# Gated cross attention with an FP4 feed-forward: a weight load moved between queues, narrower constant products at the start, other slots for four kinds of small work, and another order in the tail

## The chip, the cores and the metric

The kernel runs on one core of a Trainium2 chip. The metric is the device time of one execution in microseconds (us). Three runs of the kernel before gave a median of 556.83 us, from 555.89 to 567.92. All views shown here come from one further, profiled execution.

## The reference, cut to what matters

Eight batches of 100 query rows (width 128) attend to 1444 context rows (width 64) with 16 heads of 64 channels; the result is gated and added to `x`, and a gated feed-forward network whose operands are rounded to FP4 in blocks of 16 follows.

```python
def attention(q, kv):                       # q (8,100,128), kv (8,1444,64)
    qh, kh, vh = heads(q @ Wq), heads(kv @ Wk), heads(kv @ Wv)   # 16 heads of 64
    attn = softmax(qh @ kh.T * 64 ** -0.5)
    return merge(attn @ vh) @ Wo + bo
def fp4(x):                                 # blocks of 16 along the last axis
    scale = max(max(|x|) / 6, 1e-12)
    return GRID[searchsorted(MID, |x / scale|)] * sign(x) * scale
def ffn(x):
    gate, up = fp4(x) @ fp4(w_gate).T, fp4(x) @ fp4(w_up).T      # 352 wide
    return fp4(silu(gate) * up) @ fp4(w_down).T
x = x + tanh(g_xattn) * attention(layernorm(x), ctx)
x = x + tanh(g_ffn) * ffn(layernorm(x))
```

## The kernel before, in words

**Groups and slots.** The work is cut into 16 groups: group g is batch g // 2 and one half (8) of its heads, so 800 query-head rows. Query and key weights are multiplied together once (`head_products`, L834), so that a score is the product of a projected query (`q_hh`, `q_ls`, a high and a low part) and the raw context (`k_hl`, `k_h1`). A group has 24 slots. Slot s computes 400 columns of scores against one chunk of about 120 context rows (12 chunks, two halves), which are two matmuls (L874, L875); ScalarE turns them into `probs` (L715). Every two chunks and half, `attn_pair` (L877) multiplies four blocks of `probs` with the context (L891). The sum of the exponentials is gathered over chunks by VectorE in `acc_v` (L1044) and by GpSimd in `acc_p` (L562); `SUM_V` and `SUM_P` say who adds which chunk, and `LAST_SUM_V`, `LAST_SUM_P` say it for the last group.

**Row maxima ahead of time.** The softmax needs a maximum for each query row before the group starts. While group g runs, the scores of group g+1 are computed in 21 products (7 tiles of rows by 3 parts of the context, L803), each reduced by VectorE (L1022). VectorE then reduces the maxima once more (L1055), TensorE transposes them (`shift`, L806), and VectorE writes them into `q_ls` (L1026), which the first score of the next group reads. The tables `MAX_SLOTS` and, for group 0, `FIRST_MAX_SLOTS` give how many of these products stand in which slot.

**The ring.** All products other than scores and `attn` go through four PSUM banks, used in the order of `number_ring` (L135). TensorE waits before each use until the bank's last content has been read, so a late reader stops TensorE four uses later. The order of all work of every engine is written out by slot; nothing is reordered at run time.

**The start.** SyncE's queue issues `x` (L430), two halves of `ctxT` (L433, L434), the second half of the key and query weights (L437, L438) and then the rest. ScalarE's queue issues the first half of the query weights (L673) and the first half of the key weights in two pieces (L674, L675). TensorE multiplies a constant (`keep_warm`, L844: the identity with a column of ones spread over 512 columns; one such product is two MATMUL records in the profile) twice at the start, then works off `START`: the transposed input (L786), the head products `A` (L841), the queries (L783), twelve maxima products in the order of `FIRST_MAX`, `vo` (L762) and the first `shift`. `START_WARM` puts constant products in between: 2 ahead of the first maxima product, 3 ahead of the fourth (maxima 1), 2 ahead of the first score. VectorE splits the queries (`split_q`, L1004) after the third maxima reduction; the fourth maxima product takes the bank that this split reads.

**FP4 of the weights.** Gate, up and down weights stand side by side in a tile 1120 wide and are rounded once, by a chain of nine operations (`fp4`, L373: links 0 to 8) that wait for one another. Links 3 and 7 run on GpSimd, the others on VectorE. `W_LINK_SLOTS` gives (group, slot) of a link on VectorE, where it stands last in its slot; `W_POOL_AT` gives (group, chunk) on GpSimd. Six transposes of the result (`wT`, L763 to L771) stand in group 2 (`W_SLOTS`), and the first use is in group 3.

**Group 2 and the even groups after it.** GpSimd there computes the second layer norm's factors, adds a chunk, issues a DMA that subtracts for the low part of the keys (`split_k`, L570), and adds two chunks. VectorE meanwhile rounds `z` with links of the same `fp4`; its link 1 (L387) stands in slot 18, ahead of the reduction of the maxima (L1055) of slot 19.

**The tail** (`finish` of every engine, `FINISH`). After the last group TensorE does `proj` 0, the sums, `proj` 1 (L817, L810, L817). VectorE scales eight heads by the reciprocal sums and adds them in two chains (`last_heads`, L949), takes turns between the banks of `proj` 0 and `proj` 1, then normalizes, rounds, and after the gate and up products (L823) computes the sigmoid: ScalarE the exponential (L663) and a copy of the gate (L664), VectorE the addition of one (L413), the reciprocal in two halves (L976), and the product (L420). Nine links round the result; three transposes (L827), two copies (L669, L671), three products (L831, two records each) and the last addition (L1033) end the work. TensorE multiplies constants meanwhile: `WARM[1]` = 6 before `zT`, `WARM[2]` = 6 before `hT`.

Of the kernel before, what the change touches and what calls it, by code (L numbers as in the profile page):

```python
# [24 lines left out]
ALU = mybir.AluOpType  # L25
# [3 lines left out]
B, N, D = 8, 100, 128  # L29
# [3 lines left out]
F = 352  # L33
# [21 lines left out]
LAST_SUM_V, LAST_SUM_P = [0, 3, 6, 9, 10, 11], [1, 2, 4, 5, 7, 8]  # L55
# [17 lines left out]
W_SLOTS = {(2, slot): ('wT', i) for i, slot in enumerate((5, 13, 16, 17, 18, 21))}  # L73
# [21 lines left out]
FIRST_SLOTS = {0: [("first", 12), ("first", 13)], 1: [("first", 14), ("first", 15)], 2: [("first", 16), ("first", 17)], 3: [("first", 18), ("vo", 2)], 4: [("first", 19), ("first", 20)], 5: [("vo", 3), ("late", 0)], 6: [("q", 0)]}  # L95
# [106 lines left out]
def xattn_ffn(nc, x, ctx_in, g_xattn, g_ffn, Wo, bo, w_gate, w_up, w_down, ctxT_in, WqT, WkT, WvT, out):  # L202
    with ExitStack() as es:
# [112 lines left out]
        last_done = [sem(f"last_done{k}") for k in range(2)]  # L316

# [106 lines left out]
        def _(sp):  # L424
# [7 lines left out]
            load_x(0, 0)  # L432
            sp.dma_start(ctxT[:, 0:KC[1]], ctxT_in[0, :, 0:KC[1]]).then_inc(first_ctx, 16)  # L433
# [166 lines left out]
        def _(act):  # L600
# [34 lines left out]
            def ring_use(t, key):  # L635
# [26 lines left out]
                elif kind == "gate":  # L662
                    act.activation(e_gate[0:N, :], src[0:N, 0:F], ACT.Exp, scale=-1.0)  # L663
# [10 lines left out]
            act.dma_start(wkT[0:C, 0:4, 0, :], WkT[0:C, 0:4, :]).then_inc(qk_in[0], 16)  # L674
# [69 lines left out]
        def _(pe):  # L744
            pe.wait_ge(consts_set, 5)

            def ring_use(t, key):
# [76 lines left out]
                elif kind == "hT":  # L824
                    pe.wait_ge(hq4, LINKS * (t.down_batch() + 1))
# [18 lines left out]
            def keep_warm(times, dst):  # L844

                for _ in range(times):
                    pe.matmul(dst, ident[:, :], ones[:, 0:1].to_broadcast([128, 512]), start=True, stop=True)  # L847
# [8 lines left out]
            keep_warm(START_WARM[("score", 0)], attn[:, 0, :])  # L856

# [71 lines left out]
        def _(dve):  # L929
# [19 lines left out]
            def last_heads(t):  # L949
# [3 lines left out]
                for i in range(4):  # L953
                    for k in range(2):
                        bank, n = t.ring(("proj", k))
                        h = 4 * k + i
                        if i == 0:
                            dve.wait_ge(ring_full[bank], n)
                        else:
                            dve.wait_ge(last_done[k], i)  # L960
                        part = ring[0:N, bank, i * D:(i + 1) * D]
                        if i == 0 and k == 1:
                            op = dve.tensor_scalar(head_out[0:N, 0, :], part, rsum[0:N, h:h + 1], None, ALU.mult)
                        else:
                            chain = (y[0:N, par, :], head_out[0:N, 0, :])[k]
                            op = dve.scalar_tensor_tensor(out=chain, in0=part, scalar=rsum[0:N, h:h + 1], in1=chain, op0=ALU.mult, op1=ALU.add)
                        op.then_inc(last_done[k] if i < 3 else ring_free[bank], 1)
# [3 lines left out]
            def sigmoid(t, half):  # L971

                if half == 0:
                    dve.wait_ge(hid_done, 3 * t.batch() - 2)
# [61 lines left out]
            def add(t, c):  # L1036
# [4 lines left out]
                else:  # L1041
                    dve.wait_ge(sum_v, t.count(ADDS_V, i - 1))
# [53 lines left out]
            def group(t):  # L1096
                even = t.g % 2 == 0
                for slot in range(SLOTS):
# [9 lines left out]
                    c = (slot - ADD_LAG) // 2  # L1108
# [80 lines left out]
```

## Time and profile before

| | |
|---|---|
| median of three runs | 556.83 us |
| the profiled execution | 556.95 us |
| its span in the profile | 555.1 us |
| TensorE matmul busy | 536.5 us (97%) |
| VectorE, ScalarE, GpSimd busy | 79%, 56%, 52% |
| chain that ended last, by engine | TensorE 90%, VectorE 5%, issue 1%, ScalarE 1%, DMA 1% |

Times in the views count from the start of the span, and the execution is 1.85 us longer than its span. A row gives the start, the duration, the engine and line, the operation, what it writes and reads, a count, and in brackets how long its engine stood idle before it and what ended that. An x3 row merges three instructions into one stretch. The ends of matmuls are modelled, so a short stall inside a busy stretch doesn't show as idle time; a stall shows better in the chain of waits.

### The profile page before, as it was taken

What the parts mean: (1) busy time and instruction counts of PE and PEld (TensorE: products, weight loads), DVE (VectorE), ACT (ScalarE), POOL (GpSimd) and SP (SyncE); (2) the same over time, 40 slices, a digit from 0 to 9 for tenths busy, and PEclk for the clock granted to TensorE, in tenths of its full rate; (3) what the DMA queues carried; (4) which work ended last, traced back from release to release, by engine and by line L of the source; (5) the groups of instructions that cost most, each with busy time, mean ns of one, the idle gap of its engine ahead of it and who ended that gap; (6) DMA issues with size and microseconds to landing.
All of it is one profiled execution on the core that took longest, in us unless ns stands there. A gap on an engine that the chain in (4) does not pass through costs nothing.

```text
span 555.1 us, 8219 instructions
## 1 busy us (share of the span) xinstructions
PE 536.5 (97%) x2765; PEld 321.5 (58%) x2765; DVE 436.3 (79%) x752; ACT 313.1 (56%) x723; POOL 286.2 (52%) x264
## 2 busy tenths in 40 slices
PE   7989899989999999999999999999999999999985
PEld 4555565656566565656566565756556565745542
DVE  3668878788787978889787978789786978787565
ACT  3266546756567645665567745665567645545511
POOL 3109085573826565383826565393826566283800
PEclk9999999999999999999999999999999999999998
DMA  9402000030001100120011100120000100000000
GB/s 200 94 2 54 1 1 17 16 54 2 1 27 36 27 1 1 36 54 0 2 29 34 27 1 2 36 53 1 1 28 5 28 2 0 5 0 1 2 4 4
DMA packets 10017, 12.28 MB, mean 22 GB/s; under 512 B 4144, under 2 KB 7736, under 8 KB 9976
## 3 DMA queue, kind: packets, MB, share of 16 engines
q1 hardware_dynamic: 8728, 8.79, 6.5%
q0 software_dynamic: 560, 2.59, 3.2%
q10 hardware_dynamic: 688, 0.39, 0.3%
q8 instruction: 22, 0.36, 0.3%
q14 instruction: 19, 0.16, 0.1%
HBM read 11.35 MB, written 0.41 MB: 21 GB/s over the span
## 4 chain that ended last, share of the span: by engine, by line
PE 90%; DVE 5%; issue 1%; ACT 1%; DMA 1%; ACTq 0%; POOL 0%; DVEq 0%
PE attn L891 28%; PE scores L874 19%; PE ring L803 13%; PE scores L875 12%; PE ring L817 5%; PE ring L810 4%; PE ring L783 3%; DVE max L1022 2%; PE ring L823 2%; PE attn L847 1%; PE ring L831 1%; PE ring L806 1%; DMA wkT<-in_WkT 1%; PE ring L827 0%; DVE acc_v L1044 0%
## 5 line engine op out<-in xcount | busy, mean ns | idle before, releaser
L715 ACT ACTIVATE probs<-scores 120x400 f32<-120x400 f32 (+1 forms) x384 | 185.3, 505 | 158.8 <-PE scores L875 156.3
L1022 DVE TENSOR_REDUCE max<-ring 116x1 f32<-116x482 f32 (+2 forms) x336 | 203.8, 652 | 63.8 <-PE ring L803 62.2
L562 POOL TENSOR_TENSOR acc_p<-acc_p,probs 120x800 f32<-120x800 f32 x79 | 153.2, 1940 | 66.7 <-ACT probs L715 61.6
L891 PE MATMUL attn<-probs,ctx_n 120*64 120x400 f32 (+1 forms) x768 | 171.1, 524 | 0.2 <-ACT probs L715 0.2
L874 PE MATMUL scores<-q_hh,k_hl 128*120 128x400 f32 (+1 forms) x384 | 154.4, 402 | 0.8 <-DVE q_ls L1026 0.7
L874 PEld LDWEIGHTS scores<-q_hh,k_hl 128*120 128x120 f32 (+1 forms) x384 | 69.6, 181 | 126.2 <-ACT probs L715 90.3
L875 PE MATMUL scores<-q_ls,k_h 71*120 71x400 f32 (+1 forms) x384 | 133.0, 346 | 0.0
L803 PE MATMUL ring<-k_hl,q_hh 128*116 128x482 f32 (+2 forms) x336 | 112.2, 404 | 1.3 <-ACT q_hh L608 0.8
L875 PEld LDWEIGHTS scores<-q_ls,k_h 71*120 71x120 f32 (+1 forms) x384 | 70.3, 183 | 4.0 <-issue 0.2
L891 PEld LDWEIGHTS attn<-probs,ctx_n 120*64 120x64 f32 (+1 forms) x768 | 38.0, 134 | 52.7 <-issue 32.3
L803 PEld LDWEIGHTS ring<-k_hl,q_hh 128*116 128x116 f32 (+1 forms) x336 | 58.4, 178 | 11.2 <-DVE max L1022 3.0
L631 ACT ACTIVATE head_out<-ring,rsum 100x128 f32<-100x128 f32 x120 | 37.6, 367 | 30.7 <-PE ring L817 29.0
L1044 DVE TENSOR_TENSOR acc_v<-acc_v,probs 120x800 f32<-120x800 f32 x48 | 48.9, 1019 | 4.9 <-ACT probs L715 4.2
L501 POOL TENSOR_TENSOR stats<-stats,eps 100x1 f32<-100x1 f32 x16 | 3.0, 190 | 85.6 <-DVE stats L984 85.6
L521 POOL TENSOR_TENSOR head_out<-head_out 100x512 f32<-100x512 f32 (+2 forms) x45 | 43.4, 964 | 2.4
L562 POOL TENSOR_TENSOR acc_p<-probs 121x800 f32<-121x800 f32 x16 | 30.2, 1885 | 19.3 <-ACT probs L715 19.2
L608 ACT ACTIVATE q_hh<-ring 64x400 fp32r<-64x400 f32 x64 | 31.9, 498 | 10.9 <-PE ring L783 9.7
L817 PE MATMUL ring<-vo,attn_sb 128*100 128x128 f32 x256 | 33.3, 273 | 0.0
L817 PEld LDWEIGHTS ring<-vo,attn_sb 128*100 128x100 f32 x256 | 30.7, 166 | 1.6 <-issue 0.7
L413 POOL TENSOR_TENSOR e_gate<-e_gate,ones 100x352 f32<-100x352 f32 x7 | 6.7, 964 | 47.8 <-ACT gate L664 47.8
L810 PEld LDWEIGHTS ring<-ones,acc_v 121*100 121x100 f32 x256 | 25.0, 168 | 0.4
L1004 DVE TENSOR_TENSOR q_ls<-ring,q_hh 64x400 fp32r<-64x400 f32 x32 | 18.3, 571 | 7.3 <-ACT q_hh L608 6.1
(128 smaller groups left out, 477.9 us busy)
## 6 DMA issues: line engine op xcount, KB each, us to landing
ctx_n<-in_ctx SPq DMA_DIRECT2D x8, 360.0 KB
ctxT<-in_ctxT SPq DMA_DIRECT2D x7, 361.0 KB, 4.0
k_hl<-in_ctxT POOLq DMA_DIRECT2D x7, 361.0 KB, 4.8
wvT<-in_WvT SPq DMA_DIRECT2D x2, 256.0 KB, 5.0
wo<-in_L_xattn_Wo SPq DMA_DIRECT2D x1, 512.0 KB, 6.2
x_in<-in_x SPq DMA_DIRECT2D x8, 50.0 KB
out<-y_out SPq DMA_DIRECT2D x8, 50.0 KB
ctxT<-in_ctxT SPq DMA_DIRECT2D x2, 180.5 KB, 4.4
```

Of the source, the lines that this page charges most:

```text
L521: pool.tensor_tensor(head_out[0:N, 0:n, :], head_out[0:N, 0:n, :], head_out[0:N, n:2 * n, :], ALU.add).then_inc(head_done, 1)
L562: pool.tensor_tensor(acc_p[0:r, t.g % 2, :], left, probs[0:r, c % PROBS, :], ALU.add).then_inc(sum_p, 1)
L631: op = act.activation(head_out[0:N, h, :], ring[0:N, bank, i * D:(i + 1) * D], ACT.Copy, scale=rsum[0:N, h:h + 1])
L715: act.activation(probs[0:r, c % PROBS, k * HALF:(k + 1) * HALF], scores[0:r, slot % SCORE_BANKS, 0:HALF], ACT.Exp).then_inc(probs_full, 1)
L803: mm = pe.matmul(dst[0:rows, 0:b - a], q_hh[:, (t.g + 1) % 2, tile * TROWS:tile * TROWS + rows], k_hl[par][:, a:b], start=True, stop=True)
L810: mm = pe.matmul(dst[0:N, h:h + 1], acc_v[0:CROWS[0], (t.g + 1) % 2, h * N:(h + 1) * N], ones[0:CROWS[0], 0:1], start=True, stop=True)
L817: mm = pe.matmul(dst[0:N, i * D:(i + 1) * D], attn_sb[:, h * N:(h + 1) * N], vo[:, HG * ((t.g + 1) % 2) + 2 * i + k, :], start=True, stop= ...
L874: pe.matmul(dst, k_hl[par][:, a:a + r], q_hh[:, half, cols], start=True, stop=False)
L875: pe.matmul(dst, k_h1[par][0:C + TILES, a:a + r], q_ls[0:C + TILES, half, cols], start=False, stop=True).then_inc(scores_full, 1)
L891: mm = pe.matmul(attn[64 * i:64 * i + C, k, 0:HALF], ctx_n[0:r, par, c, :], probs[0:r, c % PROBS, k * HALF:(k + 1) * HALF], start=(j == 0) ...
L1022: dve.tensor_reduce(max3[0:rows, tile, part:part + 1], src[0:rows, 0:MAXC[part + 1] - MAXC[part]], AX.X, ALU.max).then_inc(free, 1)
L1044: dve.tensor_tensor(acc_v[0:r, t.g % 2, :], left, probs[0:r, c % PROBS, :], ALU.add).then_inc(sum_v, 1)
```

## The change

Five edits, each independent of the others:

1. The first piece of the first key weights goes from ScalarE's queue to SyncE's, behind `x` and ahead of `ctxT`.
2. In `START` the constant products are 256 columns wide in place of 512, and 2 in place of 3 stand ahead of maxima 1. In group 0 the 21 maxima products stand in other slots (the last at 19 in place of 20).
3. The links of the weights' rounding stand closer together in group 1: all VectorE links end at slot 21 of group 1 (before: slot 0 of group 2). The six transposes of group 2 move by one to three slots.
4. In the last group VectorE adds chunk 8 in place of GpSimd, and the two sums are joined in slot 22 in place of the tail.
5. In the tail the eight heads are taken bank by bank; the exponential of the gate is done in two halves, and the addition of one, now on its two halves, waits for these alone; the last link of the rounding is two instructions (256 and 96 columns), and the first transposes wait for the first of them; `WARM[1]` is 7 and `WARM[2]` is 8.

```diff
-LAST_SUM_V, LAST_SUM_P = [0, 3, 6, 9, 10, 11], [1, 2, 4, 5, 7, 8]
+LAST_JOIN_SLOT = 22
+LAST_SUM_V, LAST_SUM_P = [0, 3, 6, 8, 9, 10, 11], [1, 2, 4, 5, 7]
-W_SLOTS = {(2, slot): ('wT', i) for i, slot in enumerate((5, 13, 16, 17, 18, 21))}
+W_SLOTS = {(2, 3): ('wT', 0), (2, 14): ('wT', 1), (2, 15): ('wT', 2), (2, 16): ('wT', 3), (2, 19): ('wT', 4), (2, 20): ('wT', 5)}
-WARM = [2, 6, 6]
-START_WARM = {('max', 0): 2, ('max', 1): 3, ('shift', 0): 0, ('late', 0): 0, ('score', 0): 2}
+WARM = [2, 7, 8]
+START_WARM = {('max', 0): 2, ('max', 1): 2, ('shift', 0): 0, ('late', 0): 0, ('score', 0): 2}
-FIRST_MAX_SLOTS = {7: 1, 8: 2, 10: 1, 11: 3, 12: 2, 13: 2, 14: 2, 16: 2, 18: 3, 20: 3}
+FIRST_MAX_SLOTS = {8: 3, 9: 2, 10: 3, 12: 2, 13: 1, 14: 2, 15: 2, 18: 5, 19: 1}
-W_LINK_SLOTS = {(0, 22): 0, (1, 3): 1, (1, 5): 2, (1, 7): 4, (1, 15): 5, (1, 23): 6, (2, 0): 8}
-W_POOL_AT = {(1, 1): 3, (1, 11): 7}
+W_LINK_SLOTS = {(0, 22): 0, (1, 2): 1, (1, 6): 2, (1, 7): 4, (1, 8): 5, (1, 13): 6, (1, 21): 8}
+W_POOL_AT = {(1, 4): 3, (1, 6): 7}
...
             load_x(0, 0)
+            sp.dma_start(wkT[0:C, 0:4, 0, :], WkT[0:C, 0:4, :]).then_inc(qk_in[0], 16)
             sp.dma_start(ctxT[:, 0:KC[1]], ctxT_in[0, :, 0:KC[1]]).then_inc(first_ctx, 16)
...
+                    if t.g == GROUPS:
+                        for half in range(2):
+                            cols = slice(half * F // 2, (half + 1) * F // 2)
+                            act.activation(e_gate[0:N, cols], src[0:N, cols], ACT.Exp, scale=-1.0).then_inc(last_exp, 1)
+                    else:
+                        act.activation(e_gate[0:N, :], src[0:N, 0:F], ACT.Exp, scale=-1.0)
...
             act.dma_start(wqT[:, 0:4, :], WqT[:, 0:4, :]).then_inc(qk_in[0], 16)
-            act.dma_start(wkT[0:C, 0:4, 0, :], WkT[0:C, 0:4, :]).then_inc(qk_in[0], 16)
...
-                    pe.wait_ge(hq4, LINKS * (t.down_batch() + 1))
+                    pe.wait_ge(hq4, LINKS * (t.down_batch() + 1) + (t.g == GROUPS and k))
...
-                keep_warm(START_WARM.get(key, 0), attn[:, 0, :])
+                keep_warm(START_WARM.get(key, 0), attn[:, 0, :], 256)
...
+                for h in range(HG):
+                    (bank, n), chain = t.ring(("proj", h // 4)), h % 2
+                    if h % 4 == 0:
+                        dve.wait_ge(ring_full[bank], n)
...
+                    if t.g == GROUPS - 1 and slot == LAST_JOIN_SLOT:
+                        add_last(Turn(GROUPS), 2)
...
-                add_last(t, 1)
...
-                        swiglu(dve, t, 0)
-                        dve.wait_ge(hid_done, 3 * t.batch() - 2)
+                        for half in range(2):
+                            cols = slice(half * F // 2, (half + 1) * F // 2)
+                            dve.wait_ge(last_exp, half + 1)
+                            dve.tensor_tensor(e_gate[0:N, cols], e_gate[0:N, cols], ones[0:N, 0:1].to_broadcast([N, F // 2]), ALU.add).then_inc((last_one, hid_done)[half], 1)
+                        dve.wait_ge(last_one, 1)
...
-                        for link in range(LINKS):
+                        for link in range(LINKS - 1):
                             h_fp4_link(t, link)
+                        dve.wait_ge(hq4, LINKS * t.batch() - 1)
+                        for a, b in ((0, 256), (256, F)):
...
+                            dve.tensor_tensor(dst, mag, wide, ALU.mult).then_inc(hq4, 1)
```

## Rows read from the trace of the kernel before

**Rows 1.** Chain of waits in the first 60 us: start, duration, what held it.
```profile
1.17 0.70 ACTq L674
...
1.90 4.93 DMA wkT<-in_WkT
...
11.90 2.71 PE attn L847 x4
...
16.16 2.59 PE attn L847 x6
...
19.00 5.20 DVE max L1022 x9
...
24.96 1.92 PE attn L847 x4
```
**Rows 2.** DMA issues at 1.2 us: KB, microseconds from issue to landing.
```profile
ctxT<-in_ctxT SPq DMA_DIRECT2D x1, 180.5 KB, 4.1
wkT<-in_WkT ACTq DMA_DIRECT2D x1, 64.0 KB, 4.8
```
**Rows 3.** Timeline of the start: ScalarE's and VectorE's work on the queries.
```profile
11.94 1.02 ACT L608 ACTIVATE q_hh<-ring 64x400 fp32r<-64x400 f32 x2 [4.59 <-PE ring L783]
...
16.57 1.15 DVE L1004 TENSOR_TENSOR q_ls<-ring,q_hh 64x400 fp32r<-64x400 f32 x2
...
25.07 0.64 DVE L1026 TENSOR_TENSOR q_ls<-shift_mask,ring 7x464 fp32r<-7x464 f32 x1 [0.61 <-PE ring L806]
```
**Rows 4.** Timeline of group 0's end, VectorE and TensorE.
```profile
52.90 1.79 DVE L1022 TENSOR_REDUCE max<-ring 116x1 f32<-116x482 f32 x3 [1.06 <-PE ring L803]
...
57.53 0.36 PE L806 MATMUL ring<-ident,maxes 116*7 116x116 f32 x2 [1.45 <-DVE maxes L1055]
```
**Rows 5.** Timeline of group 1: links on GpSimd and VectorE, maxima reductions.
```profile
69.15 2.10 POOL L391 TENSOR_TENSOR w_abs<-w_raw,w_small 128x1120 f32<-128x1120 f32 x1 [13.54 <-DVE w_small L389]
...
73.37 0.73 DVE L393 TENSOR_SCALAR w_t<-w_abs 128x1120 int32<-128x1120 int32 x1
...
79.83 1.81 DVE L1022 TENSOR_REDUCE max<-ring 116x1 f32<-116x482 f32 x3 [0.77 <-PE ring L803]
82.23 2.36 DVE L1022 TENSOR_REDUCE max<-ring 116x1 f32<-116x482 f32 x4 [0.59 <-PE ring L803]
...
91.07 1.32 DVE L397 SCALAR_TENSOR_TENSOR w_abs<-w_abs,w_t 128x1120 f32<-128x1120 f32 x1
```
**Rows 6.** Timeline of group 2 (first three rows) and group 4 (last).
```profile
117.04 0.88 POOL L570 DMA_DIRECT2D k_hl<-in_ctxT  x1 [0.30 <-POOL scratch L568]
117.17 2.70 DVE L387 TENSOR_SCALAR f_small<-f_small 100x8 f32<-100x8 f32 x1
...
120.09 0.36 PE L806 MATMUL ring<-ident,maxes 116*7 116x116 f32 x2 [1.58 <-DVE maxes L1055]
...
181.54 0.16 DVE L387 TENSOR_SCALAR f_small<-f_small 100x8 f32<-100x8 f32 x1
```
**Rows 7.** Timeline of the last group's end and the tail.
```profile
525.69 0.82 PE L831 MATMUL ring<-downT,hT 128*100 128x128 f32 x6
...
532.82 0.35 DVE L963 TENSOR_SCALAR head_out<-ring,rsum 100x128 f32<-100x128 f32 x1 [0.37 <-PE ring L817]
...
534.86 0.29 DVE L969 TENSOR_TENSOR y<-y,head_out 100x128 f32<-100x128 f32 x1
...
541.28 0.46 ACT L663 ACTIVATE e_gate<-ring 100x352 f32<-100x352 f32 x1 [0.99 <-PE ring L823]
...
542.13 0.52 DVE L413 TENSOR_TENSOR e_gate<-e_gate,ones 100x352 f32<-100x352 f32 x1 [2.56 <-ACT gate L664]
...
549.98 0.73 PE L827 MATMUL ring<-ident,h_fp 100*128 100x100 f32 x3 [2.97 <-DVE h_fp L401]
...
551.20 1.57 PE L831 MATMUL ring<-downT,hT 128*100 128x128 f32 x6 [0.49 <-ACT hT L671]
```
**Rows 8.** Stretch of the tail: busy time by engine, then granted TensorE clock.
```profile
550.00:551.00 1.00, 0.71 (x3) 0.38 (x3) 0.00 (x0) 0.42 (x2) 0.00 (x0) 0.50 0.00 0
```

More of the change, by code:

```diff
@@ L316, in xattn_ffn @@
         last_done = [sem(f"last_done{k}") for k in range(2)]
+        last_exp = sem("last_exp")
+        last_one = sem("last_one")
         ln1_stats = sem("ln1_stats")
@@ L842, in head_products, with keep_warm @@
                 return mm
-            def keep_warm(times, dst):
+            def keep_warm(times, dst, n=512):
                 for _ in range(times):
-                    pe.matmul(dst, ident[:, :], ones[:, 0:1].to_broadcast([128, 512]), start=True, stop=True)
+                    pe.matmul(dst[:, 0:n], ident[:, :], ones[:, 0:1].to_broadcast([128, n]), start=True, stop=True)
             pe.wait_ge(consts_set, 5)
@@ L952, in last_heads @@
                 wait_reads(dve, (t, ("sum", 0)))
[L953 to L967, printed above, removed]
+                first_bank, first_n = t.ring(("proj", 0))
+                for h in range(HG):
+                    (bank, n), chain = t.ring(("proj", h // 4)), h % 2
+                    if h % 4 == 0:
+                        dve.wait_ge(ring_full[bank], n)
+                    if h == 5:
+                        dve.wait_ge(ring_free[first_bank], first_n)
+                    elif h == 7:
+                        dve.wait_ge(last_done[1], 2)
+                    elif h >= 2:
+                        dve.wait_ge(last_done[chain], h // 2)
+                    part = ring[0:N, bank, (h % 4) * D:(h % 4 + 1) * D]
+                    if h == 1:
+                        op = dve.tensor_scalar(head_out[0:N, 0, :], part, rsum[0:N, h:h + 1], None, ALU.mult)
+                    else:
+                        total = (y[0:N, par, :], head_out[0:N, 0, :])[chain]
+                        op = dve.scalar_tensor_tensor(out=total, in0=part, scalar=rsum[0:N, h:h + 1], in1=total, op0=ALU.mult, op1=ALU.add)
+                    op.then_inc(ring_free[bank] if h % 4 == 3 else last_done[chain], 1)
+                dve.wait_ge(last_done[0], 4)
                 wait_reads(dve, (t, ("proj", 0)), (t, ("proj", 1)))
@@ L971, in sigmoid @@
             def sigmoid(t, half):
-                if half == 0:
+                if half == 0 and t.g < GROUPS or half == 1 and t.g == GROUPS:
                     dve.wait_ge(hid_done, 3 * t.batch() - 2)
@@ L1041, in add @@
                 else:
-                    dve.wait_ge(sum_v, t.count(ADDS_V, i - 1))
+                    joined = t.g == GROUPS - 1 and 2 * c + ADD_LAG > LAST_JOIN_SLOT
+                    dve.wait_ge(sum_v, t.count(ADDS_V, i - 1 + joined))
                     left = acc_v[0:r, t.g % 2, :]
@@ L1152, in finish @@
                         swiglu(dve, t, 2)
-                        for link in range(LINKS):
+                        for link in range(LINKS - 1):
                             h_fp4_link(t, link)
+                        dve.wait_ge(hq4, LINKS * t.batch() - 1)
+                        for a, b in ((0, 256), (256, F)):
+                            n = (b - a) // BLOCK
+                            wide = f_small[0:N, 0, a // BLOCK:b // BLOCK].rearrange("p (n o) -> p n o", o=1).to_broadcast([N, n, BLOCK])
+                            mag, dst = [w[0:N, a:b].rearrange("p (n k) -> p n k", k=BLOCK) for w in (f_abs, h_fp4)]
+                            dve.tensor_tensor(dst, mag, wide, ALU.mult).then_inc(hq4, 1)
                     ring_use(t, key)
```

5 lines of the change are left out of this document (2 added, 3 removed).

## The prediction

> **What bounds the kernel now.** I read the shares first (the table above): TensorE is busy for 97% of the span and makes 90% of the chain that ended last. Engines beside it matter only where TensorE waits for them. So I went on to the chain of waits and looked for pieces that are not products the result needs. They lie at four places. In the first 27 us the chain runs through a weight load, three stretches of constant products and nine maxima reductions [rows 1]. At the end of group 0 TensorE stands for 1.45 us, until the maxima are reduced [rows 4]; in group 2 it stands for 1.58 us on the same step [rows 6]. In the tail one engine at a time works, and the transposes find TensorE idle for 2.97 us [rows 7]. The groups from 3 to 14 are dense and none of their instructions is touched, so I take nothing there. The sum is made against the profiled execution, 556.95 us, which is its span of 555.1 and 1.85 around it; the median of the runs is 556.83, so the two agree within 0.12.
>
> **Edit 1, the weight load.** The head products wait for the last piece of the first key weights, issued on ScalarE's queue at 1.90 after another piece of 0.70 issue time, and landing 4.93 later, at 6.83 [rows 1]. Now that piece is issued at about 1.17. The one issued there landed in 4.8 [rows 2], so I expect 5.97. Its partner goes second on SyncE's queue at about 1.2, where `ctxT` landed in 4.1 [rows 2]; with 4.1 to 4.93 it lands at 5.3 to 6.1. I take 6.0: minus 0.85, bounds minus 0.7 and minus 0.9. On SyncE's queue the two halves of `ctxT` and everything behind are issued 0.70 later. The first half then lands at 1.2 + 0.7 + 4.1 = 6.0. ScalarE's copies of it are wanted by VectorE only after the scaled head products, some 3 us after the products begin, and that wait hides them; with no cover at all the cost would be 0.7.
>
> **Edit 2, constant products.** Four records take 2.71 ahead of the first maxima product, six take 2.59 ahead of the fourth, four take 1.92 ahead of the first score [rows 1]. Six in 2.59 are 0.43 each, the 2.4 GHz level; four in 2.71 are a mix of 0.43 and twice that, so TensorE went up to the high level within them, after two bursts of products with a gap between. Half as wide at the low level, four records take 4 x 0.43 = 1.7 in place of 2.7. The first product then runs at the low level and is some 0.2 to 0.3 longer; the next ones hide behind VectorE, which needs 5.20 / 9 = 0.58 for each reduction [rows 1]. The copy of the queries ends at 11.94 + 1.02 = 12.96 [rows 3], or 12.1 after edit 1, ahead of the constants' end: they begin at 11.90 - 0.85 = 11.05 and end at 12.75. So 1.0 goes and 0.3 comes back: minus 0.7. Ahead of the fourth product the constants shrink from 2.59 to 4 x 0.22 = 0.9. But that product also needs the bank which VectorE's split of the queries frees at 16.57 + 1.15 = 17.72 [rows 3], while its reduction starts at 19.00 [rows 1]. Load, product and signal want about 0.6 after the split, so minus 0.6 is left of the 1.7. Ahead of the first score 1.92 become 0.96; the score also needs VectorE's write into `q_ls`, which ends at 25.07 + 0.64 = 25.71 [rows 3]. It could start at 25.8 in place of 26.88: at most minus 0.96, at least minus 0.5; I take minus 0.6. Sum of the start with edit 1: minus 2.75. Bounds: minus 3.2 with 0.9 for edit 1 and the larger value at the score; minus 0.6 if the clock goes up late, so that edit 1 alone counts, less 0.25 for the longer first product (first rival).
>
> **Edit 2, slots of group 0.** The last three reductions begin behind slot 20's products, and TensorE then waits 1.45 for the transposed maxima, to 57.53 [rows 4]. Now five products stand in slot 18 and one in slot 19. Slot 18's reductions began at 52.90 [rows 4]; with two more products ahead they begin some 0.15 to 0.4 later, and six of 0.58 end at 56.5 to 56.8. Transposing can begin at 56.7 to 57.0, so minus 0.7 (bounds minus 0.4 and minus 1.45). The number of products between slots 8 and 21 stays the same. Three to five of them in one slot meet four banks, but at 0.22 a product and 0.58 a reduction a fifth waits about 0.2, which is inside that bound.
>
> **Edit 3, the links.** The work is the same; what counts is who waits behind a link. GpSimd's link 3 took 2.10 from 69.15; VectorE's link 4 ran at 73.37 [rows 5]. It started when link 2 was done. Link 2 now stands one slot later, behind slot 6's reduction; a slot is about a 24th of a group's 31 to 33 us, 1.4, so link 3 runs from about 70.7 to 72.8, still ahead of 73.4: no new wait. Link 5 goes into the idle time behind slot 8. Link 6, 1.32 long, now stands between the reduction of slot 13 and the two of slot 14. Those three are 1.81 from 79.83, and the four of slot 15 begin at 82.23 after 0.59 idle [rows 5]. With 1.32 put in, the first four-bank use that suffers is slot 15's last product: it needs the bank that slot 14's second reduction frees, now at 79.83 + 1.81 + 1.32 = 82.96. Four products at 0.22, of which the first was ready at 82.23, put the fourth's start near 82.6. TensorE loses 0.35. If link 6 finds GpSimd's addition ahead of it, more; I take plus 0.5, bounds 0 and plus 2.5 (the hold in rows 6). Link 8 at slot 21 delays an addition that is needed a group later, and GpSimd's link 7 ahead of chunk 6's addition leaves that addition several slots of reserve.
> In group 2 VectorE's link L387 took 2.70 in place of 0.16 in group 4; it began at 117.17, 0.13 after GpSimd's DMA at 117.04, and the maxima stood behind it [rows 6]. As many transposes stand ahead of slot 17's maxima as before, so the order of the two stays, and the hold with it. Only the norm's statistics, and GpSimd's chain behind them, come a little earlier, by the two transposes moved from slot 13 to 14: three took 0.73 at the low level [rows 7, 8], so two make about 0.2. Link 8 no longer stands at this group's start. I take minus 0.3; bounds 0 and minus 2.5, the whole hold.
>
> **Edit 4** moves one addition of 800 columns and the join. Both ends of the sums wait for `down` in slot 22 on VectorE's order and for `proj` 0 on TensorE's, which hide it: 0, with bounds of one such addition, 1.32 x 800 / 1120 = 0.9, to either side.
>
> **Edit 5, the tail.** VectorE idled 0.37 before the second head because it took the bank of `proj` 1 second [rows 7]; with four heads of bank 0 first this goes, and the last addition at 534.86 comes at 534.4: minus 0.4 (bounds minus 0.3 and minus 0.45). The addition of one started at 542.13, after the exponential (541.28, 0.46) and the copy of the gate [rows 7]. Half an exponential lies between 0.23 and 0.46, so the halves are ready near 541.6 and 541.85; two additions of about 0.3 end at 542.2 in place of 542.65: minus 0.45 (bounds minus 0.1 and minus 0.6). The split last link lets two transposes begin 0.1 earlier. Then the clock: transposes took 0.73 and the six products 1.57, while the same six took 0.82 at 525.69 [rows 7]; the granted clock had fallen to 0.50, the 1.2 GHz level, after 2.97 without work [rows 7, 8]. Four more records of 0.43 end the constants at 547.0 + 1.7 - 0.4 = 548.3, and the transposes come at 549.98 - 0.95 = 549.0. A gap of 0.7 should keep the high level: 0.75 from the products, 0.35 from the transposes, minus 1.1 (0 if it falls anyway). The two records added before `zT` lie beside VectorE's ten small operations; uncovered they would cost 0.86. Tail: minus 2.05.
>
> **Sum.** -2.75 - 0.7 + 0.5 - 0.3 + 0 - 2.05 = -5.3, so 556.95 - 5.3 = 551.65; I say 551.6.
>
> **Rivals.**
> (a) *The clock at the start.* With less constant work TensorE reaches the high level only at the scores. For it: the rise fell inside the very records that are halved. Against: the products behind are moved up, so TensorE is hardly less occupied. Then edit 2's gain at the start goes and its first product is longer, 1.9 + 0.25: 553.7.
> (b) *Link 6 held by GpSimd* as L387 was [rows 6]. For it: both engines now work closer together, and GpSimd's pieces are up to 2.10 long [rows 5]. Against: a hold lasts only for what is left of one piece, and the 2.70 had a DMA issue and an addition in a row. Plus 2 in group 1: 553.6.
> The Trainium skill, "SBUF - State Buffer", section "Who interferes with whom", speaks against this edit: VectorE instructions with two SBUF inputs, like link 6, and GpSimd instructions reading SBUF exclude each other, and the later one fully blocks. The trace's 2.70 agrees in kind; by that rule (b) holds whenever an addition is under way at that moment.
> (c) *The hold of group 2 goes.* A shift of 0.13 between the two engines decides it [rows 6]. The moves in slots 13 to 17 rather bring GpSimd's DMA forward, which is against it. Minus 2: 549.6.
> (d) *Slower: the hold spreads.* If in the even groups 4 to 12 VectorE's link also falls behind GpSimd's DMA, each pays group 2's wait of 1.58: 5 x 1.58 = 7.9, so 559.5. It decides when the link starts after the DMA instead of before it. Against it: in these groups nothing is moved, and group 4 got free although group 2 was held.
> (e) *The change does little*: earlier groups only run into waits for data behind them: if only the tail's 0.85 without the clock and half a microsecond at the start stay, 555.6.
>
> **How the numbers follow.** Forecast 0.57, (a) 0.13, (b) 0.12, (c) 0.10, (d) 0.03, (e) 0.05. Its own spread with the bounds above is 550.3 to 553. The range takes in (a), (b) and (c): 549.4 to 555.0; outside lie (d), (e) and combinations. Over 2% is 11 us, about what a measurement of this kernel can tell from no change; every case except a far larger (d) lies within it: faster 0.01, same 0.97, slower 0.02.
>
> **What would show it.** Right: head products near 6.0; the nine reductions from about 16.9; first score near 24; TensorE's wait before L806 in group 0 at 0.6 to 0.9; link 6 at 1.3 to 1.7 and a short delay at slot 15; L387 of group 2 still over 2 us; the eight heads without a pause among them; clock at 1.00 through L831, with six products in 0.82. Wrong: low-level durations of L803 past the twelfth maxima product, a hold of 2 us on link 6, or another length of the groups from 4 to 13.

## The result and the profile after

The kernel after took 548.46 us (median of ten runs, 547.86 to 552.08), the kernel before beside it 557.24 (555.89 to 567.92): a ratio of 0.984, 95% interval 0.981 to 0.987, or 8.8 us less. The forecast was 5.3 less, and 548.46 lies below its range. The profiled execution took 547.33 us, its span 545.5, and 9.6 less than the one before; it is one of the quicker runs.

To find the place I cut both spans at the first exponential of each group (ScalarE, L715 before, L723 after: the edits move line numbers by up to 23).

| stretch of the span, us | before | after | difference | forecast |
|---|---|---|---|---|
| start, to the first exponential | 27.28 | 20.72 | -6.56 | -2.75 |
| group 0 | 33.80 | 32.76 | -1.04 | -0.7 |
| group 1 | 30.11 | 30.63 | +0.52 | +0.5 |
| group 2 | 33.11 | 32.58 | -0.53 | -0.3 |
| groups 3 to 14 | 377.20 | 377.28 | +0.08 | 0 |
| group 15 and tail | 53.63 | 51.55 | -2.08 | -2.05 |

One row misses: the start. First the chain of waits there (start, duration, what held it), against [rows 1]:

```profile
1.76 3.41 PE attn L855 x4
5.26 0.93 PE ring L849 x8
...
7.13 1.12 PE ring L791 x8
8.27 0.50 ACT q_hh L612
...
9.34 0.49 PE ring L811
...
13.28 5.20 DVE max L1034 x9
...
19.23 1.07 PE attn L855 x4
```

Before, the chain ran through a DMA that ended at 6.83, and the head products came at 6.87. Now they come out of TensorE's own work, with no wait between, and are done at 6.2. The DMA issues at 1.2 us (KB, us from issue to landing), against [rows 2], where the same piece took 4.8:

```profile
wkT<-in_WkT ACTq DMA_DIRECT2D x1, 64.0 KB, 3.0
wkT<-in_WkT SPq DMA_DIRECT2D x1, 64.0 KB, 3.6
```

Both pieces land by 4.8, 2.0 ahead of before. The second thing is the clock. Instructions by line and form in two stretches of the start, first before, then after (count, busy us, mean ns of one):

```profile
L841 PE MATMUL ring<-wkT,wqT 128*128 128x128 f32 x8 | 2.1, 441 | 1.2 <-DMA wkT<-in_WkT 1.2
```
```profile
L849 PE MATMUL ring<-wkT,wqT 128*128 128x128 f32 x8 | 1.1, 278 | 0.0
```

The same product takes 441 ns before and 278 after: the 1.2 GHz level and the 2.4 GHz level. TensorE's clock records rise at 13.71 us before and at 4.69 after; ahead of the first rise there is no record, and the level is read from the durations. So the head products cost half, the queries 1.12 in place of 2.00, and the constants behind them run at the high level too.

Groups 0 to 2 and the tail went as the table says. Timeline of group 0's end, against [rows 4], then of group 1 and group 2, against [rows 5, 6] (start, duration, engine, line, operation, what it writes and reads, and in brackets the idle time before it):

```profile
46.00 3.49 DVE L1034 TENSOR_REDUCE max<-ring 116x1 f32<-116x482 f32 x6 [1.43 <-PE ring L811]
49.59 0.18 DVE L1068 TENSOR_REDUCE maxes<-max 116x7 f32<-116x21 f32 x1
...
49.91 0.36 PE L814 MATMUL ring<-ident,maxes 116*7 116x116 f32 x2
...
72.78 1.32 DVE L400 SCALAR_TENSOR_TENSOR w_abs<-w_abs,w_t 128x1120 f32<-128x1120 f32 x1
72.88 1.54 POOL L529 TENSOR_TENSOR y<-x_res,head_out 100x128 f32<-100x128 f32 x1
...
109.50 0.88 POOL L574 DMA_DIRECT2D k_hl<-in_ctxT  x1 [0.31 <-POOL scratch L572]
109.85 2.49 DVE L390 TENSOR_SCALAR f_small<-f_small 100x8 f32<-100x8 f32 x1
...
112.56 0.36 PE L814 MATMUL ring<-ident,maxes 116*7 116x116 f32 x2 [1.29 <-DVE maxes L1068]
```

In group 0 six reductions run in a row and the transposes come 0.14 after the last maxima; the wait of 1.45 is gone. In group 1 link 6 took its plain 1.32. It met GpSimd all the same: the addition at L529 started 0.10 later and took 1.54, where it took 0.45 before. That agrees with the Trainium skill, "SBUF — State Buffer", section "Who interferes with whom": of the two engines the one that comes second waits. The chain of waits in group 1 shows who pays for link 6:

```profile
72.87 1.23 DVE w_abs L400
74.10 1.15 DVE max L1034 x2
...
75.29 0.47 PE ring L811
```

Slot 14's reductions stand behind the link, and TensorE's product at 75.29 waits for them. In group 2 the hold on link 1 is still there, 2.49 for rows of eight numbers.

Timeline of the tail, against [rows 7]:

```profile
526.37 0.34 DVE L977 SCALAR_TENSOR_TENSOR head_out<-ring,rsum,head_out 100x128 f32<-100x128 f32 x1
526.85 0.29 DVE L981 TENSOR_TENSOR y<-y,head_out 100x128 f32<-100x128 f32 x1
...
533.26 0.53 ACT L670 ACTIVATE e_gate<-ring 100x176 f32<-100x176 f32 x2 [0.99 <-PE ring L831]
533.61 0.59 DVE L1165 TENSOR_TENSOR e_gate<-e_gate,ones 100x176 f32<-100x176 f32 x2 [2.05 <-ACT e_gate L670]
...
541.24 0.45 PE L835 MATMUL ring<-ident,h_fp 100*128 100x100 f32 x3 [0.53 <-DVE h_fp L1177]
...
542.25 0.87 PE L839 MATMUL ring<-downT,hT 128*100 128x128 f32 x6 [0.57 <-ACT hT L680]
```

And the stretch of the last products, against [rows 8] (busy time by engine, then the granted clock, here 1.00 in place of 0.50):

```profile
542.00:543.00 1.00, 0.74 (x6) 0.69 (x6) 0.00 (x0) 0.11 (x1) 0.00 (x0) 1.00 0.00 0
```

Counted from the first exponential of the last group (501.50 before, 493.96 after), the last addition to `y` moved from 33.36 to 32.89 (-0.47), the end of the addition of one from 41.15 to 40.24 (0.44 more), the transposes from 48.48 to 47.28 (0.29 more), and from there to the end 5.15 became 4.27 (-0.88).

### The profile page after: what moved, and what is told of

It is laid out like the page before. It is cut to its first block, busy times and chain, and to the rows that moved or that the text cites. A ratio compares the mean times of both kernels' runs of the same rounds, so it can differ in the third digit from the quotient of the medians.

```text
span 545.5 us, 8230 instructions
## 1 busy us (share of the span) xinstructions
PE 532.3 (98%) x2769; PEld 319.1 (58%) x2769; DVE 439.1 (80%) x755; ACT 313.9 (58%) x724; POOL 285.8 (52%) x263
## 4 chain that ended last, share of the span: by engine, by line
PE 90%; DVE 6%; issue 1%; ACT 1%; POOL 0%; DVEq 0%; ACTq 0%; POOLq 0%
PE attn L899 28%; PE scores L882 19%; PE ring L811 13%; PE scores L883 12%; PE ring L825 5%; PE ring L818 4%; DVE max L1034 3%; PE ring L791 3%; PE ring L831 2%; PE ring L839 1%; PE ring L814 1%; PE attn L855 1%; ACT q_hh L612 1%; DVE e_gate L988 0%; PE ring L770 0%
## 5 line engine op out<-in xcount | busy, mean ns | idle before, releaser
L723 ACT ACTIVATE probs<-scores 120x400 f32<-120x400 f32 (+1 forms) x384 | 185.8, 506 | 156.9 <-PE scores L883 154.5
L566 POOL TENSOR_TENSOR acc_p<-acc_p,probs 120x800 f32<-120x800 f32 x78 | 151.6, 1943 | 67.1 <-ACT probs L723 62.6
L1057 DVE TENSOR_TENSOR acc_v<-acc_v,probs 120x800 f32<-120x800 f32 x49 | 51.0, 1040 | 3.7 <-ACT probs L723 3.0
L818 PE MATMUL ring<-ones,acc_v 121*100 121x1 f32 x256 | 23.9, 223 | 0.0
```

The costliest lines, as they stand in the source:

```text
L566: pool.tensor_tensor(acc_p[0:r, t.g % 2, :], left, probs[0:r, c % PROBS, :], ALU.add).then_inc(sum_p, 1)
L723: act.activation(probs[0:r, c % PROBS, k * HALF:(k + 1) * HALF], scores[0:r, slot % SCORE_BANKS, 0:HALF], ACT.Exp).then_inc(probs_full, 1)
L818: mm = pe.matmul(dst[0:N, h:h + 1], acc_v[0:CROWS[0], (t.g + 1) % 2, h * N:(h + 1) * N], ones[0:CROWS[0], 0:1], start=True, stop=True)
L1057: dve.tensor_tensor(acc_v[0:r, t.g % 2, :], left, probs[0:r, c % PROBS, :], ALU.add).then_inc(sum_v, 1)
```

## The experiments

The question was where the start's extra 3.8 came from. The first theory: the earlier load closes the gap ahead of the head products, TensorE works on without a pause, and its clock rises some 9 us sooner. The rival: the clock has nothing to do with it or moves on its own, and what counts is the landing, or the narrow constants. Lines with + and - are against the kernel named.

**One edit alone.** The kernel before with edit 1:

```diff
+            sp.dma_start(wkT[0:C, 0:4, 0, :], WkT[0:C, 0:4, :]).then_inc(qk_in[0], 16)
-            act.dma_start(wkT[0:C, 0:4, 0, :], WkT[0:C, 0:4, :]).then_inc(qk_in[0], 16)
```

> The kernel before with edit 1 alone (first key weights on SyncE's queue). Theory A (the earlier landing closes TensorE's gap ahead of the head products, and with no gap the clock rises some 9 us earlier): head products at 5.1 to 5.3 with records of 0.28, queries likewise, the first maxima product near 10.0 in place of 14.0, the end 4.6 us earlier: 552.6 against 557.2. Theory B (the landing counts, the clock's rise does not hang on it): head products at 5.3 with records of 0.42, the end 1.6 us earlier: 555.6. My prediction on record had 0.85 for this edit.

It took 553.34 us beside 557.72, ratio 0.993 (0.990 to 0.997), so 4.4 less by the medians and 3.7 by the ratio (whose bounds lie 2.0 us to either side here, and 1.0 to 2.8 in the other runs). The term was sized at 0.85. The medians mix executions with and without a stretch at the low clock later on. The mean granted clock of each run tells them apart (it is 0.995 in the profile before, which is low again only in the tail): five runs with 0.994 or 0.995 took 552.8 to 553.3, and the five of the kernel before with 0.995 took 556.7 to 557.3, so 3.8 less by the medians of these. TensorE's timeline at the start:

```profile
1.75 3.75 PE L847 MATMUL attn<-ones,ident 128*128 128x512 f32 x4 [1.75 <-POOL ident L496]
5.30 0.37 PE L786 MATMUL ring<-ident,x_hat 100*128 100x100 f32 x1
5.46 1.15 PE L841 MATMUL ring<-wkT,wqT 128*128 128x128 f32 x8
7.57 1.11 PE L783 MATMUL ring<-xT,a_all 128*128 128x100 f32 x8 [0.95 <-DVE a_all L1018]
8.51 1.91 PE L847 MATMUL attn<-ones,ident 128*128 128x512 f32 x4
9.86 0.78 PE L803 MATMUL ring<-k_hl,q_hh 128*116 128x482 f32 x1
```

The head products come 1.41 sooner; they take 0.93 less, the queries 0.89 less, and the four constant records behind them 1.0 less. That is 4.2, and the first maxima product indeed moved from 14.04 to 9.86, with constants of the old width. All groups and the tail kept their lengths.

The constants alone, on the kernel before, and the kernel after with the old load, and with the old widths:

```diff
-                keep_warm(START_WARM.get(key, 0), attn[:, 0, :])
+                keep_warm(START_WARM.get(key, 0), attn[:, 0, :], 256)
```

> The kernel before with the narrower and fewer constant products of the start alone. Both theories: the gap ahead of the head products stays, so the clock rises late, near 13 to 14, and the start gains what the prediction said for this edit, 1.9: 555.3. If the narrower products by themselves made the clock rise early (rival), head products would still be at 6.9 but with records of 0.28, and the end would come 4 us earlier.

> The changed kernel with the first key weights back on ScalarE's queue. Theory A: the gap is back, head products at 6.9 with records of 0.42, first score near 24, the end 4 us later than the changed kernel: 552.5. Theory B: 1.6 us later, 550.1.

> The changed kernel with the constant products of the start 512 columns wide and three ahead of the fourth maxima product again. By the profile of the changed kernel (four narrow records end at 9.13, the queries' copies at 9.3; the split ends at 12.7): the first product comes at 10.0 in place of 9.34, the fourth some 0.7 later still, the score about 0.9 later still: 2.3 us later, 550.7. If the narrow width cost the clock (rival a of the prediction), the wide one would not be slower, and the runs would have a higher mean clock.

The narrow constants alone took 555.66 (ratio 0.996, 0.993 to 0.999), 2.1 less, near the 1.9 of the prediction's three terms; but the ten runs lie between 552.2 and 558.4 with mean clocks from 0.980 to 0.995, so this median is no clean reading of the terms. The kernel after with the old load took 551.98 (0.989, 0.984 to 0.994): the load is worth 3.5 by the medians there, 2.6 by the ratios. With wide constants it took 549.83 (0.986, 0.984 to 0.988), 1.4 above the median of the kernel after; in the profiles, beside another one with the same load and a clock that rose at about the same time (7.93 and 7.67), the first exponential came at 23.91 against 21.96, so 1.95 for the constants.

**The gap alone.** The kernel before with one more constant product in the gap, and the kernel after with one fewer:

```diff
-WARM = [2, 6, 6]
+WARM = [3, 6, 6]
...
-WARM = [2, 7, 8]
+WARM = [1, 7, 8]
```

> The kernel before with three constant products in place of two at the very start, nothing else: TensorE is then occupied until the late key weights land at 6.8. Theory A (the gap ahead of the head products decides when the clock rises): the clock is up by the head products in most runs, so that they and the queries take 2.0 less and the end comes 1.5 to 2.5 us earlier than the kernel before, although no data lands earlier. Theory B (the rise hangs on something else): head products at about 7.3 with records of 0.42, the end 0 to 0.5 later.

> The changed kernel with one constant product in place of two at the very start, so that TensorE stands still for about 1.3 us before the transposed input, with the early landing kept. Theory A: the clock rises late as in the kernel before, head products and queries take 2.1 and 2.0 in place of 1.0 and 1.1, the end comes 2 to 3 us later: 551. Theory B (the rise hangs on nothing that TensorE does there): no change, 548.5, or a little less since the transposed input can start 0.2 earlier.

More useless work made the kernel before a little faster: 555.78 beside 557.15 (0.997, 0.995 to 0.999). TensorE's timeline of that one, then of the kernel after with the gap opened:

```profile
1.75 4.60 PE L847 MATMUL attn<-ones,ident 128*128 128x512 f32 x6 [1.75 <-POOL ident L495]
...
6.91 1.16 PE L841 MATMUL ring<-wkT,wqT 128*128 128x128 f32 x8 [0.47 <-DMA wkT<-in_WkT]
```
```profile
4.74 0.43 PE L794 MATMUL ring<-ident,x_hat 100*128 100x100 f32 x1 [0.93 <-DVE x_hat L999]
4.96 1.96 PE L849 MATMUL ring<-wkT,wqT 128*128 128x128 f32 x8
7.87 2.00 PE L791 MATMUL ring<-xT,a_all 128*128 128x100 f32 x8 [0.95 <-DVE a_all L1030]
```

In the first the head products begin where they began before (6.91, 6.87) and run at the high level; the first exponential is at 24.53, 2.75 sooner, though nothing lands sooner. Runs with the same mean clock of 0.995 say nearly the same: three with the gap filled took 554.2 to 554.8, four of the kernel before beside them 557.0 to 557.6. In the second they begin sooner than in the kernel after (4.96) but at the low level; the first exponential is at 24.74, 4.0 later. Of that, 2.2 is there when `vo` begins (19.03 against 16.82), the price of the late rise; the other 1.8 belongs to a second fall, at 19.75. The six runs took 549.2 to 553.9, median 550.17; by the ratio, 0.984 (0.981 to 0.986), the kernel isn't told apart from the kernel after. Its three runs with a mean clock of 1.00 took 549.2 to 549.4, the six of the kernel after 548.1 to 548.6. So one profile with the gap shows a late rise and its price, and the runs show that not every execution pays it. The start in the profiles:

| us | before | old load | gap opened | narrow only | gap filled | load only | wide | after |
|---|---|---|---|---|---|---|---|---|
| TensorE idle ahead of the head products (or of `xT`) | 1.20 | 1.31 | 0.93 | 1.68 | 0.47 | 0 | 0 | 0 |
| clock up at | 13.71 | 14.64 | 12.93 | 4.73 | 5.35 | 5.61 | 7.93 | 4.69 |
| queries at the high level | no | no | no | no | yes | yes | yes | yes |
| head products, ns a product | 441 | 441 | 427 | 288 | 288 | 287 | 427 | 278 |
| head products at | 6.87 | 6.98 | 4.96 | 6.95 | 6.91 | 5.46 | 5.47 | 5.10 |
| first exponential at | 27.28 | 27.22 | 24.74 | 24.11 | 24.53 | 23.09 | 23.91 | 20.72 |

The kernel with the narrow constants alone runs the instructions of the one before until the queries are done, gap included; its clock rose already at 4.73, fell in the gap's wake at 8.14 and rose again at 14.97, so that the head products ran at the high level and the queries at the low one. In the six profiles below with the start of the kernel after, the clock first rose at 4.67 to 7.67. So in the ten profiles with no gap there, or one of 0.47, the queries ran at the high level (281 or 282 ns a product), and in the four with one of 0.93 to 1.68 at the low level (431 or 432). (In all fourteen TensorE stands still for 0.95 just ahead of the queries.) The head products don't split that way: with no gap ahead of them they took 278 to 427 ns, as the rise came at 4.67 to 7.93, and that moment varies from execution to execution.

**Slots of group 0.** The kernel after with the old table:

```diff
-FIRST_MAX_SLOTS = {8: 3, 9: 2, 10: 3, 12: 2, 13: 1, 14: 2, 15: 2, 18: 5, 19: 1}
+FIRST_MAX_SLOTS = {7: 1, 8: 2, 10: 1, 11: 3, 12: 2, 13: 2, 14: 2, 16: 2, 18: 3, 20: 3}
```

> The changed kernel with the old slots of group 0's maxima products. TensorE's wait ahead of L814 at the end of group 0 is back at 1.45 in place of 0.15, group 0 is 33.8 in place of 32.76: 1.0 later in runs whose mean clock stays at 0.999 or above, 549.5. Theory C (this wait is one place where the clock falls for some microseconds in part of the runs): some runs show a mean clock of 0.99 or less and are 2 to 4 us later than the others; without theory C all runs lie within 1 us of 549.5.

It took 550.99 (0.991, 0.988 to 0.994). Group 0 is 1.05 longer, 33.81, and the wait of 1.45 is back. The median is 2.5 above the kernel after, and the clocks go with that: one run of five kept a mean of 1.00 and took 549.45, the other four, at 0.991 to 0.997, took 550.5 to 552.8. Of the kernel after nine runs of eleven, the profiled one among them, kept 0.999 or more.

**Links.** The kernel after with the old links and transposes (edit 3 undone):

```diff
-W_LINK_SLOTS = {(0, 22): 0, (1, 2): 1, (1, 6): 2, (1, 7): 4, (1, 8): 5, (1, 13): 6, (1, 21): 8}
-W_POOL_AT = {(1, 4): 3, (1, 6): 7}
+W_LINK_SLOTS = {(0, 22): 0, (1, 3): 1, (1, 5): 2, (1, 7): 4, (1, 15): 5, (1, 23): 6, (2, 0): 8}
+W_POOL_AT = {(1, 1): 3, (1, 11): 7}
```

> The changed kernel with edit 3 undone (links of the weights' rounding and the six transposes where they were). Prediction's step: group 1 loses the 0.5 that link 6 costs at slot 15 (30.1 in place of 30.63), group 2 gets the 0.5 back (33.1 in place of 32.6), the sum is the same: 548.5. If link 6 were held by GpSimd, or if the closer links were worth more than the profile shows, group 1 and the time would move apart by more than 0.5.

It took 549.38 (0.988, 0.986 to 0.990): 548.4 and 548.6 in two runs with a mean clock of 1.00, where 548.5 was expected, and 550.2 and 550.3 in two with 0.993. Group 1 lasts 30.09 and group 2 33.13: edit 3 costs 0.54 in the one and gives 0.55 back in the other. Then the hold of group 2: link 1 of the rounding of `z` moved behind the maxima (first), and links 1 to 3 moved behind the write into `q_ls` too (second); the third adds link 6 of the weights in slot 10.

```diff
-for link in [i for i in range(LINKS) if Z_SLOTS[i] == slot]:
+for link in [i for i in range(LINKS) if (19 if t.g == 2 and i == 1 else Z_SLOTS[i]) == slot]:
...
+for link in [i for i in range(LINKS) if (20 if t.g == 2 and i in (1, 2, 3) else Z_SLOTS[i]) == slot]:
...
-(1, 13): 6
+(1, 10): 6
```

> The changed kernel with VectorE's second link of group 2 moved from slot 18 to slot 19, behind the reduction of the maxima. If the hold by GpSimd (2.49 on that link) is what TensorE waits for there: its wait of 1.29 goes, group 2 falls from 32.6 to about 31.3, the end comes 1.3 us earlier, 547.2, and the hold turns up on this link or the next one, with nobody behind it. If the link's place did not matter: 548.5.

> The changed kernel with links 1, 2 and 3 of the rounding in group 2 moved to slot 20, behind the write of the maxima into q_ls (one link moved to slot 19 left a wait of 0.75 ahead of that write). If the held links are all that delays the step: no wait over 0.3 there, group 2 at 31.2 to 31.4 in place of 32.58, the end 1.2 earlier than the changed kernel: 547.2. If the hold only moves on to the write: 32.2 as with one link moved.

> As the kernel with links 1, 2 and 3 behind the write, and link 6 of the weights at slot 10 of group 1 in place of slot 13, where VectorE has 0.76 of idle time. Theory (slot 15's last product waits for slot 14's reduction, pushed by link 6): group 1 falls from 30.63 to 30.1 to 30.3, 0.3 to 0.5 less in all: 546.8. Rival (link 6 now meets GpSimd's additions of heads and is held): group 1 as before or longer.

The first took 547.54 (0.982, 0.980 to 0.984), with group 2 at 32.17, only 0.41 shorter. VectorE's timeline there, and TensorE's wait:

```profile
110.01 0.17 DVE L1068 TENSOR_REDUCE maxes<-max 116x7 f32<-116x21 f32 x1
110.10 2.20 DVE L390 TENSOR_SCALAR f_small<-f_small 100x8 f32<-100x8 f32 x1
...
112.57 1.87 DVE L394 TENSOR_TENSOR f_abs<-z,f_small 100x128 f32<-100x128 f32 x1
114.47 1.00 DVE L1038 TENSOR_TENSOR q_ls<-shift_mask,ring 7x812 fp32r<-7x812 f32 x1
...
115.61 0.42 PE L882 MATMUL scores<-q_hh,k_hl 128*121 128x400 f32 x1 [0.74 <-DVE q_ls L1038]
```

The maxima come in time, but the hold moved with the link, and the write into `q_ls` now stands behind it. In the third kernel the write is ahead of the links:

```profile
111.57 1.00 DVE L1038 TENSOR_TENSOR q_ls<-shift_mask,ring 7x812 fp32r<-7x812 f32 x1 [1.40 <-PE ring L814]
112.60 1.71 DVE L390 TENSOR_SCALAR f_small<-f_small 100x8 f32<-100x8 f32 x1
...
114.58 0.29 DVE L394 TENSOR_TENSOR f_abs<-z,f_small 100x128 f32<-100x128 f32 x1
```

Link 1 is still held, and nobody waits for it. Group 2 lasts 31.23 in the second kernel (547.34; 0.985, 0.982 to 0.988) and 31.45 in the third (546.65; 0.983, 0.981 to 0.985), where link 6 no longer costs group 1 anything (30.10); group 3 gives 0.31 of it back (31.67 against 31.36). By its median the third kernel is the quickest of the study. Against the kernel after its profile gains 0.53 + 1.13 - 0.31 = 1.35 in groups 1 to 3; the two ratios overlap.

**The tail's clock.** The kernel after with two constant products fewer ahead of the last transposes:

```diff
-WARM = [2, 7, 8]
+WARM = [2, 7, 6]
```

> The changed kernel with six constant products in place of eight ahead of the last transposes. Prediction's step: TensorE is idle for about 2.3 us in place of 0.53, the granted clock falls before or at the transposes, the six products take about 1.6 in place of 0.87 and the transposes 0.3 more: the tail is 1.1 us longer, 549.6. If the clock were not what those products gained: no change.

It took 549.13 (0.985, 0.982 to 0.987), and the tail is 0.70 longer. TensorE's last work and the clock:

```profile
542.27 0.45 PE L835 MATMUL ring<-ident,h_fp 100*128 100x100 f32 x3 [2.25 <-DVE h_fp L1177]
543.28 1.57 PE L839 MATMUL ring<-downT,hT 128*100 128x128 f32 x6 [0.57 <-ACT hT L680]
```
```profile
542.00:543.00 1.00, 0.45 (x3) 0.29 (x3) 0.29 (x2) 0.34 (x2) 0.00 (x0) 0.97 0.00 0
543.00:544.00 1.00, 0.72 (x3) 0.75 (x4) 0.00 (x0) 0.14 (x2) 0.00 (x0) 0.50 0.00 0
```

After 2.25 without work the clock fell, but only at 542.94, behind the transposes: the six products pay 0.70, the transposes nothing.

## Why the prediction missed

**Edit 1 is the step that failed.** The term was minus 0.85. Alone it measured 3.7 to 4.4, and taken out of the kernel after 2.6 to 3.5. It failed in two places.
- *Landing.* The prediction gave the moved piece the 4.1 that `ctxT` took on SyncE's queue and its partner the 4.8 of the piece issued at its place. They took 3.6 and 3.0. Both durations were read while 180 KB of `ctxT`, issued at 1.2, were in flight; now that load is issued behind the small pieces. With the new order of issue the piece on ScalarE's queue took 2.7 to 3.0 in all ten profiles that have it, with the old one 4.7 to 4.8 in all four. I read a duration as if it belonged to the transfer; it changed with the order of issue. That `ctxT` beside it is the reason fits, but no run moved `ctxT` alone. Landing at 4.8 in place of 6.0 was more than was wanted: the head products then waited for TensorE's own work, and moved by 1.41 with edit 1 alone. In the profile after it is 1.77, as the clock there rose already within the first constants, which are 0.34 shorter.
- *Clock.* The rise was taken to stay within the constants that come behind the queries. The prediction left the head products and queries at their old length, 2.08 and 2.00, and took the first constants at the low level. It had seen the cause: "two bursts of products with a gap between". It did not ask what becomes of the clock when edit 1 closes that gap. This is the larger half: 2.8 of the 4.2 in the profile with edit 1 alone, and 2.75 with the gap filled and the load untouched.

The size in the profile after is a favourable one. Seven profiles share the start of the kernel after; their first exponentials lie between 20.70 and 23.58, with a median of 21.52, which is 5.8 ahead of the one profile before. With the other rows of the table, -5.8 - 1.0 + 0.5 - 0.5 + 0.1 - 2.1 = -8.8, as much as the difference of the medians; since the rows come from single profiles, part of that agreement may be luck.

**Edit 2.** The constants were forecast at minus 1.9 in three terms and measured 2.1 alone, 1.4 by median or 1.95 by profile within the kernel after. In that pair of profiles, with the clock up by the queries in both, the first reduction came 0.39 sooner (forecast 0.7), the nine reductions 0.71 more (0.6) and the exponential 0.85 more (0.6). Rival (a), a clock that goes up late, shows in its low-level first product: 962 ns in the three profiles with narrow constants and a gap, 471 to 480 in the seven without a gap. With the gap opened the first exponential is at 24.74, 2.54 ahead of before. That this lies near the forecast of -2.75 is luck: the head products came 1.91 sooner in place of 0.85, and the second fall took 1.8 back. With the old load and such a fall, at 21.47, the narrow constants left the first exponential where it was, at 27.22. Slots: minus 0.7 forecast, 1.04 measured. The prediction had the last reductions begin 0.15 to 0.4 later than slot 18's did; counted from the first exponential they began 0.34 sooner (25.28 against 25.62), and the wait went altogether.

**Edit 3.** Plus 0.5 came as +0.52, at slot 15 as forecast. Rival (b) didn't come: link 6 was ahead of GpSimd's addition and GpSimd was held. Rival (c) didn't either: the hold stayed at 2.49, and the wait behind it was 1.29 in place of 1.58. Together the edit is worth nothing, as the sum of -0.3 and +0.5 said within 0.2.

**Edit 4** cost nothing: the reciprocal of the sums stands 30.36 behind the last group's first exponential before and 30.35 after.

**Edit 5** was forecast at -2.05 and measured -2.08, by -0.47 (heads, forecast -0.4), -0.44 (addition of one, -0.45), -0.29 (split last link and what stands about it, -0.1) and -0.88 (clock, -1.1). The clock's term was too large. The transposes took 0.45, as they did with two constants fewer, when the fall came behind them; it is the products that hang on the constants.

Rival (d), the hold spreading to groups 4 to 12, didn't come: groups 3 to 14 differ by 0.08. Rival (e) is out by the medians (its 555.6 took the tail without the clock at 0.85, where the terms give 0.95).

**What stays open.** Why the clock rose at 4.73 in the kernel with narrow constants alone, whose gap was the longest, isn't settled. The Trainium skill, "TensorE: Matmul & The Clock Gate", Part 1, says that the number of slow products at a start differs from run to run of one kernel; the rises at 4.67 to 7.67 in one and the same start agree. So what a gap changes in a median is known only by the runs: 1.4 less when it is filled in the kernel before, and between nothing (by the ratios) and 1.7 (by the medians) when it is opened in the kernel after. How the rest of edit 1's gain divides between landing and clock over many executions stays open.

## What to carry to other kernels

When a load is moved, its landing need not be the figure that it had in its old place: ask which large transfer was in flight beside it. When an edit closes a gap of TensorE near the start, price all products behind the gap at both clock levels, since the rise may move with it. And moving an instruction out of a hold by a slot may carry the hold along; ask what stands behind it in its new place.

## What had not been expected of the hardware

*A short wait may cost far more than itself.* In the profile of the kernel with narrow constants alone, and in the one with the gap filled, the granted clock fell after group 0's wait of 1.45, at 55.93 and 56.55; in the kernel with the old load it fell after group 2's wait of 1.27 (at 120.45), and with the old slots there too (115.59). Windows of the first (us, busy time by engine, granted clock):

```profile
55.00:56.00 1.00, 1.00 (x6) 0.28 (x2) 0.97 (x2) 0.00 (x0) 0.00 (x0) 0.97 0.00 0
...
60.00:62.00 2.00, 2.00 (x9) 0.99 (x8) 0.00 (x0) 0.99 (x2) 0.00 (x0) 0.50 0.00 0
...
66.00:67.00 1.00, 1.00 (x7) 0.91 (x6) 0.33 (x2) 0.29 (x1) 0.00 (x0) 0.91 0.00 0
```

TensorE is busy throughout and runs at the low level until 66.17; groups 0 and 1 took 35.20 and 33.31 in place of 33.80 and 30.11, so 4.6 more. The same wait left the clock at 1.00 in the kernel before. A kernel that takes such waits away, as edit 2's slots do, may also take away the chance of a fall. That may be why the old slots cost 2.5 by the medians where the profile shows 1.05 in group 0, and four of their five runs have a lower mean clock. It is argued, not shown: in that one profile the fall came behind group 2's wait, which the kernel after has too, and made group 2 1.49 longer.

*Less constant work may have its own price.* In three of the ten profiles with narrow constants (old load, gap opened, second kernel of the links) the clock fell again at 15.7 to 21.5, within the stretch of VectorE's nine reductions, and rose at 25.9 to 28.3; in none of the four with wide constants did it. So few profiles don't show that the width is the cause. In the second kernel of the links `vo` began 0.47 later than in the kernel after and the first exponential, at 23.58, 2.86 later.
